# Convolution with preceding group norm on TensorE: all array tiles 32x32 in place of a mix of 64x32 and 32x32

**Profile.** How to read it: one execution, slowest core, us unless ns; L and a number is a source line. 1 busy time by engine, 2 the same in 40 slices (tenths; PEclk the granted TensorE clock), 3 DMA queues, 4 the chain that set the end, 5 groups by cost and what they waited for, 6 DMA issues and landing times.

```text
span 6539.5 us, 167994 instructions
## 1 busy us (share of the span) xinstructions
PE 6236.9 (95%) x74176; PEld 1052.5 (16%) x74176; DVE 1424.5 (22%) x2460; ACT 1711.8 (26%) x1553; POOL 591.4 (9%) x1059
## 2 busy tenths in 40 slices
PE   2999999999999999999999999999999999999999
PEld 0111111111111111111111111111111111111111
DVE  6332113321133101331113311223012331022100
ACT  0222222222222222222222222222222222222222
POOL 0000010000000000000010000100000000000000
PEclk9999999999999999999999999999999999999999
DMA  7665666756566566766666666666666666655454
GB/s 273 219 215 203 218 191 216 226 202 215 191 218 225 199 214 193 217 205 214 223 186 219 205 221 209 200 215 204 219 206 203 213 206 217 207 162 177 154 172 153
DMA packets 334159, 1344.60 MB, mean 206 GB/s; under 512 B 38800, under 2 KB 38928, under 8 KB 301200
## 3 DMA queue, kind: packets, MB, share of 16 engines
q1 hardware_dynamic: 184688, 805.91, 40.8%
q0 software_dynamic: 147456, 536.94, 21.9%
q10 hardware_dynamic: 1824, 0.14, 0.0%
HBM read 805.45 MB, written 536.87 MB: 205 GB/s over the span
## 4 chain that ended last, share of the span: by engine, by line
PE 95%; DVE 2%; issue 1%; DMA 1%; ACT 1%; SPq 0%; DVEq 0%; ACTq 0%; POOL 0%; POOLq 0%
PE conv L395 47%; PE conv L405 45%; PE conv L410 3%; DMA stat_tile<-x_dram 1%; DVE bn_x L602 1%; DVE mv_mid L490 0%; ACT out_tile L344 0%; ACT out_tile L346 0%; DVE wts L541 0%; DVE bn_mid L476 0%; DVE newton L531 0%; DVE x_tile L556 0%; PE conv L371 0%; PE conv L367 0%; SPq L183 0%
## 5 line engine op out<-in xcount | busy, mean ns | idle before, releaser
L410 PE MATMUL conv<-x_tile,wts 32*32 32x512 f32 x24576 | 3334.1, 602 | 0.0
L405 PE MATMUL conv<-x_tile,wts 32*32 32x512 f32 x24576 | 3334.0, 602 | 0.0
L395 PE MATMUL conv<-x_tile,wts 64*32 64x512 f32 x24576 | 3281.4, 604 | 34.9 <-DVE bias L562 34.9
L342 ACT ACTIVATE out_tile<-conv,bias 128x1024 f32<-128x1024 f32 x512 | 570.6, 1114 | 4619.3 <-PE conv L410 4619.3
L476 DVE BATCH_NORM_STATS2 bn_mid<-out_tile 128x6 f32<-128x512 f32 x1024 | 658.7, 685 | 2241.6 <-ACT out_tile L342 1989.6
L468 DVE BATCH_NORM_STATS2 bn_x<-stat_tile 128x6 f32<-128x512 f32 x896 | 550.6, 679 | 2013.8 <-DMA stat_tile<-x_dram 2013.8
L405 PEld LDWEIGHTS conv<-x_tile,wts 32*32 32x32 f32 x24576 | 530.4, 103 | 2591.3 <-issue 2591.3
L395 PEld LDWEIGHTS conv<-x_tile,wts 64*32 64x32 f32 x24576 | 475.9, 105 | 2612.3 <-issue 2612.3
L346 ACT ACTIVATE out_tile<-conv,bias 64x1024 f32<-64x1024 f32 x512 | 569.3, 1112 | 13.1
L344 ACT ACTIVATE out_tile<-conv,bias 64x1024 f32<-64x1024 f32 x512 | 567.4, 1108 | 13.0
L297 POOL DMA_DIRECT2D mid_dram<-out_tile x512 | 273.8, 535 | 2845.6 <-ACT out_tile L342 2319.2
(11 more groups left out here) (48 smaller groups left out, 123.9 us busy)
## 6 DMA issues: line engine op xcount, KB each, us to landing
stat_tile<-x_dram SPq DMA_DIRECT2D x256, 1024.0 KB, 8.8
mid_dram<-out_tile POOLq DMA_DIRECT2D x512, 512.0 KB, 6.7
out_dram<-out_tile POOLq DMA_DIRECT2D x512, 512.0 KB, 5.3
x_tile<-x_dram SPq DMA_DIRECT2D x504, 512.0 KB, 6.0
x_tile<-mid_dram SPq DMA_DIRECT2D x504, 512.0 KB, 4.3
x_tile<-x_dram SPq DMA_DIRECT2D x8, 480.0 KB, 6.6
x_tile<-mid_dram SPq DMA_DIRECT2D x8, 480.0 KB, 6.4
x_tile<-pad_row SPq DMA_DIRECT2D x16, 32.0 KB
```

The lines of the kernel that those rows point to most:

```text
L342: act.activation(out_tile[:, slot, 0], conv[:, parity, 0], ACT.Identity, bias=bias[:, 0:1]).then_inc(evicted, 1)
L395: nc.tensor.matmul(columns_of(parity, i, 2 * h + 1, c), wts[part, WHOLE, kw], rows_of(HALF * h, HALF, 2 * j + i, c, kw), start=(kw == 0), ...
L405: nc.tensor.matmul(columns_of(parity, i, 2 * h, c), wts[part, SPLIT, kw], rows_of(HALF * h, TILE, slot, c, kw), start=first, stop=end)
L410: last = nc.tensor.matmul(columns_of(parity, i, 2 * h, 1 - c), wts[part, SPLIT, kw], rows_of(TILE * q, TILE, above, 1 - c, kw), start=firs ...
```

**Old kernel.**

- median of 3 runs: 6538.94 us
- profiled execution, its own time: 6541.13 us
- its span: 6539.5 us
- mean granted clock of TensorE: 0.984
- PE busy: 6236.9 us (95%)
- VectorE busy: 1424.5 us (22%)
- ScalarE busy: 1711.8 us (26%)
- GpSimd busy: 591.4 us (9%)
- moved: 1344.60 MB, mean 206 GB/s
- chain that ended last: PE 95%, VectorE 2%, DMA 1%, ScalarE 1%

**Task.**

```python
x = normal((8, 8, 1024, 1024))                 # n, c, h, w

def _gn(v, G=4, eps=1e-5):                     # 4 groups of 2 channels, over the whole image
    g = v.reshape(B_, G, C_ // G, H_, W_)
    m = jnp.mean(g, axis=(2, 3, 4), keepdims=True)
    s = jnp.var(g, axis=(2, 3, 4), keepdims=True)
    return ((g - m) / jnp.sqrt(s + eps)).reshape(v.shape)

# conv: 3x3, stride 1, padding 1, 8 -> 8 channels, with bias
x = x + conv(_gn(x), L0_conv_weight) + L0_conv_bias
x = x + conv(_gn(x), L1_conv_weight) + L1_conv_bias
```

**Patch.** The 64x32 matmuls are gone. Each quarter of a block now has a main matmul (its own 32 input partitions) and one from above (the 32 partitions before, for quarter 0 those of the block before), both 32x32. In mid unit, after three taps, the halves exchange: the main matmuls go on to the second half of the columns and those from above to the first. A tap step has 16 matmuls where it had 12 (a unit 96 for 72, by program), and in a step each of the 16 squares of the array is used once. The matmuls that sum the bias change in the same way, 24 for 12 in a pass, and the weights are built accordingly.

```diff
@@ -35,7 +34,8 @@
 SLOTS = 2 * TRIP
 LAST_SLOT = SLOTS - 1
 PASSES = 2 * IMAGES
-WHOLE, SPLIT = range(2)
+MAIN, ABOVE = range(2)
+QUARTERS = P // TILE
 HALVES = SIDE // BANK
 
 RING = 4
@@ -56,10 +56,8 @@
 
 
 
-MEETS_WHOLE = ((2, 0, 0, 2), (3, 0, 1, 1), (4, 0, 2, 0), (5, 1, 3, 0), (6, 2, 3, 0), (7, 3, 3, 0))
-MEETS_MAIN = ((0, 0, 2, 0), (1, 1, 3, 0), (2, 2, 3, 0), (3, 3, 3, 0))
-MEETS_ABOVE = ((2, 0, 0, 2), (3, 0, 1, 1))
-BANDS = 2 * 2 * (len(MEETS_WHOLE) + len(MEETS_MAIN) + len(MEETS_ABOVE))
+MEETS = (((0, 0, 2, 0), (1, 1, 3, 0), (2, 2, 3, 0), (3, 3, 3, 0)), ((2, 0, 0, 2), (3, 0, 1, 1)))
+BANDS = 2 * QUARTERS * sum(len(m) for m in MEETS)
 
 
 def stat_at(g):
@@ -100,7 +98,7 @@
         mid_group = sb("mid_group", [P, GROUPS])
         average = sb("average", [P, P])
         wts = sb("wts", [P, 2, KW, TILE])
-        plain = sb("plain", [P, KW, TILE])
+        plain = sb("plain", [P, 2, KW, TILE])
         bias = sb("bias", [P, 1])
         bn_x = sb("bn_x", [P, STATS * STAT_PARTS, 6])
         bn_mid = sb("bn_mid", [P, MID_PARTS, 6])
@@ -372,12 +364,13 @@
                                  stop=True).then_inc(var_summed, 1)
                 pe.wait_ge(taken_known, p + 1)
                 pe.sem_inc(unit_begun)
-                for j in range(P // TILE):
-                    for kw in range(KW):
-                        last = nc.tensor.matmul(
-                            conv[TILE * j:TILE * (j + 1), 0, 0, GROUPS:GROUPS + 1],
-                            plain[0:HALF, kw], taken[0:HALF, :],
-                            start=(kw == 0), stop=(kw == KW - 1))
+                for j in range(QUARTERS):
+                    for kind in (MAIN, ABOVE):
+                        for kw in range(KW):
+                            last = nc.tensor.matmul(
+                                conv[TILE * j:TILE * (j + 1), 0, 0, GROUPS:GROUPS + 1],
+                                plain[0:TILE, kind, kw], taken[0:TILE, :],
+                                start=(kind == MAIN and kw == 0), stop=(kind == ABOVE and kw == KW - 1))
                 last.then_inc(bias_summed, 1)
 
             def rows_of(first, rows, slot, c, kw):
@@ -388,28 +381,20 @@
                 column = TILE * ((quarter + 2 * i) % 4)
                 return conv[column:column + TILE, parity, i, c * BANK:(c + 1) * BANK]
 
-            def whole(parity, j, c, kw):
-                for i in range(2):
-                    for h in range(2):
-                        part = slice(HALF * h, HALF * (h + 1))
-                        nc.tensor.matmul(columns_of(parity, i, 2 * h + 1, c), wts[part, WHOLE, kw],
-                                         rows_of(HALF * h, HALF, 2 * j + i, c, kw),
-                                         start=(kw == 0), stop=(kw == KW - 1))
-
-            def split(parity, j, c, kw):
+            def add(parity, j, c, kw):
                 first, end = c == 0 and kw == 0, c == 1 and kw == KW - 1
                 for i in range(2):
                     slot = 2 * j + i
-                    for h in range(2):
-                        part = slice(HALF * h, HALF * h + TILE)
-                        nc.tensor.matmul(columns_of(parity, i, 2 * h, c), wts[part, SPLIT, kw],
-                                         rows_of(HALF * h, TILE, slot, c, kw), start=first, stop=end)
-                        q = 1 if h else 3
+                    for q in range(QUARTERS):
                         part = slice(TILE * q, TILE * (q + 1))
-                        above = slot if h else (slot - 1) % SLOTS
-                        last = nc.tensor.matmul(columns_of(parity, i, 2 * h, 1 - c),
-                                                wts[part, SPLIT, kw],
-                                                rows_of(TILE * q, TILE, above, 1 - c, kw),
+                        nc.tensor.matmul(columns_of(parity, i, q, c), wts[part, MAIN, kw],
+                                         rows_of(TILE * q, TILE, slot, c, kw), start=first, stop=end)
+                    for q in range(QUARTERS):
+                        above = (q - 1) % QUARTERS
+                        part = slice(TILE * above, TILE * (above + 1))
+                        last = nc.tensor.matmul(columns_of(parity, i, q, 1 - c), wts[part, ABOVE, kw],
+                                                rows_of(TILE * above, TILE,
+                                                        slot if q else (slot - 1) % SLOTS, 1 - c, kw),
                                                 start=first, stop=end)
                 return last
 
@@ -421,20 +406,13 @@
                 pe.sem_inc(unit_begun)
 
 
-                whole(parity, j, 0, 0)
-                split(parity, j, 0, 0)
-                whole(parity, j, 0, 1)
-                split(parity, j, 0, 1)
-                whole(parity, j, 0, 2)
-                split(parity, j, 0, 2).then_inc(half_added, 1)
-                whole(parity, j, 1, 0)
+                for kw in range(KW):
+                    last = add(parity, j, 0, kw)
+                last.then_inc(half_added, 1)
                 pe.wait_ge(half_added, UNITS * p + TRIP * t + (j + 1))
                 pe.sem_inc(unit_begun)
-                split(parity, j, 1, 0)
-                whole(parity, j, 1, 1)
-                split(parity, j, 1, 1)
-                whole(parity, j, 1, 2)
-                last = split(parity, j, 1, 2)
+                for kw in range(KW):
+                    last = add(parity, j, 1, kw)
                 last.then_inc(conv_done, 1)
 
             pe.wait_ge(setup_loaded, SETUP)
@@ -536,7 +514,7 @@
                 wait_for_all()
                 after_all(dve.tensor_reduce(own_rstd[:, :], picked[:, 1], AX_X, ALU.add))
                 wait_for_all()
-                dve.tensor_scalar(plain[:, :, :], band[:, layer, WHOLE], own_rstd[:, 0:1], None,
+                dve.tensor_scalar(plain[:, :, :, :], band[:, layer], own_rstd[:, 0:1], None,
                                   ALU.mult).then_inc(taken_known, 1)
                 after_all(dve.tensor_scalar(wts[:, :, :, :], band[:, layer], own_rstd[:, 0:1], None,
                                             ALU.mult))
```

More of the change, by code:

```diff
@@ L126, in conv_preact_blocks @@
         constants = sem("constants")
-        CONSTANTS = 1 + 6 + 2 + 2
+        CONSTANTS = 1 + 2 * QUARTERS + 2 + 2
         rows_loaded = [sem(f"rows_loaded{s}") for s in range(SLOTS)]
@@ L266, in _ @@
             pool.wait_ge(constants, 1)
-            for h in range(2):
-                part = slice(HALF * h, HALF * (h + 1))
[L270 to L274, removed]
+            for q in range(QUARTERS):
+                part = slice(TILE * q, TILE * (q + 1))
+                for kind, moved in ((MAIN, CH), (ABOVE, -3 * CH)):
+                    alone(pool.affine_select(ident[part, kind], one[part, :], [[-1, TILE]],
                                              ALU.is_equal, 0.0, moved, 1))
@@ L323, in _ @@
             for layer in range(2):
-                for h in range(2):
[L325 to L330, removed]
+                for q in range(QUARTERS):
+                    for kind in (MAIN, ABOVE):
+                        for met in MEETS[kind]:
+                            load_taps(layer, kind, TILE * q, met)
             def evict(n, g, first_image):
@@ L402, in split @@
                     slot = 2 * j + i
-                    for h in range(2):
-                        part = slice(HALF * h, HALF * h + TILE)
-                        nc.tensor.matmul(columns_of(parity, i, 2 * h, c), wts[part, SPLIT, kw],
-                                         rows_of(HALF * h, TILE, slot, c, kw), start=first, stop=end)
-                        q = 1 if h else 3
-                        part = slice(TILE * q, TILE * (q + 1))
-                        above = slot if h else (slot - 1) % SLOTS
-                        last = nc.tensor.matmul(columns_of(parity, i, 2 * h, 1 - c),
-                                                wts[part, SPLIT, kw],
-                                                rows_of(TILE * q, TILE, above, 1 - c, kw),
+                    for q in range(QUARTERS):
+                        part = slice(TILE * q, TILE * (q + 1))
+                        nc.tensor.matmul(columns_of(parity, i, q, c), wts[part, MAIN, kw],
+                                         rows_of(TILE * q, TILE, slot, c, kw), start=first, stop=end)
+                    for q in range(QUARTERS):
+                        above = (q - 1) % QUARTERS
[3 more added lines that the diff above has]
+                                                        slot if q else (slot - 1) % SLOTS, 1 - c, kw),
                                                 start=first, stop=end)
```

**Effect.** The kernel now needs 38.4% less time.

The kernel after takes 4027.77 us (median of four runs, 4014.63 to 4030.26), the kernel before 6538.98 us beside it: a ratio of 0.6155, 95% interval 0.6142 to 0.6169. That is inside the forecast range.

What follows compares the result with a forecast made beforehand. TensorE, busy 95%, bounds the kernel before; after the change the transfers would: 3880 us for about 1300 MB, 120 us of start and some 200 us at the ends of passes give 4200 us, range 3700 to 5000.

Steps and rivals of the forecast that it cites:

- The cause of the gain: Convolution matmuls: 64x32 and 32x32 ones stream in turn, eight tiles working and eight idle; sixteen equal squares would run together.
- TensorE's new step: Tap step after the change: two passes at 0.45 us make 0.90 to 1.00 us, a unit 5.4 to 6.0 us.
- TensorE's floor of the whole kernel: Whole kernel after the change: 512 units take 2760 to 3070 us; TensorE alone would allow about 3300 us.
- The limit after the change: Whole kernel after the change: the transfers, still 1342 MB, become the limit; ScalarE and VectorE stay below.
- The rate of the transfers: DMA queues: full use would be 334 to 356 GB/s; about 1300 MB at 335 GB/s are 3880 us.
- The fifteen turns from pass to pass: Ends of passes, where little is moved: some 200 us added to the transfer time.
- six steps of 2.01 us: Unit of the kernel before: six tap steps make 12.08 us, and 512 units 6185 us.
- steps of 1.8 us: Tap step if four streams into one group of rows can't run at once: time near 5800 us; no separate chance.
- The way to a slower time: Matmuls overlap no further, each costing as today: 96 for 72 in a unit, about 8600 us; slower given 0.08.
- The fear that four streams into one group of rows can't run at once: Tap step of sixteen squares: it would stay near 1.8 us, the time near 5800 us; no separate chance.

**Why the prediction was right, and which of its terms were off.**

**The cause of the gain: shown.** The forecast read from the timeline that the 64x32 matmuls (the tall ones) and the 32x32 ones (the squares), though on different tiles of the array, streamed in turn, so that half of the array always stood idle, and that squares alone would stream in all sixteen tiles at once. Four measurements carry this. In the kernel after, sixteen squares start within about 0.1 us, and a unit (two blocks, six tap steps) takes 6.74 us where it took 12.06. With these squares put back into the old order of array columns the kernel took 4017.55 us, as good as the 4027.77 of the change itself, so the order was nothing. With the old shapes grouped, so that they changed 4 times in a unit for 12, it took 5939.77 us of 6538.98, and the two shapes still streamed in turn. So changes of shape explain 599 us of the 2511 gained, and with the four that were left some 900 (an estimate at the same 0.15 us for a change); the other 1600 us come from filling the array. With the squares of the old kernel made tall as well (other products, transfers cut) it took 3220.01 us, with a unit of 5.52 us in layer 1. So one shape, whichever, is what fills the array. From pass to pass it was 0.43 us within a shape and 0.54 and more across a change, and the records of the two shapes overlap by at most 0.07 us, where one hands over to the other. The Trainium skill says in "TensorEngine Tiling (Array Packing)", section Key Properties, that changing the tiling mode, "not just tile", drains TensorE, and that different tiles can work in parallel. The traces agree with both.

**TensorE's new step was sized too short.** The forecast said 0.90 to 1.00 us for a tap step and 5.4 to 6.0 us for a unit, two passes at the old distance. The first step of a unit does take 0.86 us, the second 1.07, and a unit takes 6.74. TensorE's floor of the whole kernel was put at about 3300 us; with the transfers cut to 391 MB it is 3822.14 us. What adds the 1.5 us to a unit's 5.2 us of streaming is only narrowed down. Some 0.4 us lie between the last pass of a unit and the first of the next, 0.86 us apart in place of 0.43; all tall, the kernel loses nearly the same there (0.80 us apart) and, in layer 1, nothing elsewhere. The other 1.1 us lie in the steps behind the first. They don't shrink with the columns: with 256 in place of 512 a unit took 4.3 to 4.6 us, which is 1.7 to 2.0 above its streaming. That time also shows that giving out the 192 pairs of weight load and matmul doesn't need 35 ns each. All squares and all tall differ in the number of matmuls (96 and 48 in a unit), in the shape and in how many write to one group of array columns at once (four and two); no run separates these, so the cause of the 1.1 us stays open.

**The limit after the change was only half right.** The forecast had the transfers set the whole time. They set seven of sixteen passes, those of layer 0 of the first seven images: 7.6 us a unit, against 6.74 when the transfers are cut, and still 7.2 to 7.4 us with two thirds of the matmuls left out. In the other nine passes TensorE is the limit: a unit takes 6.74 us with all transfers and with few. In layer 1 of the first seven images, at a DMA share of 1.00, the two are nearly even, since with two thirds of the matmuls left out a unit there still took 6.4 to 6.5 us. The last image has no next image whose statistics are loaded beside it and runs at 6.74 us in both layers. These loads alone don't make the difference between the layers, as layer 1 has them too (14 tiles of 1 MB in 208 us, against 16 in 235).

**The rate of the transfers was sized too low.** The forecast scaled moderate loads up to a full DMA share and got 334 to 356 GB/s; it used 335. A pass of layer 0 moved 341 GB/s, close to that, but one of layer 1 moved 377, and with two thirds of the matmuls left out the whole kernel averaged 361 GB/s (1344.55 MB in 3724.7 us). So the transfers need at most 3724 us and not 4200. The two errors have opposite signs: TensorE was slower than thought, the transfers faster, and the measured 4028 us lie above both floors, 3822 and 3724 us, since the layers have different limits. That 4200 came within 4% of it is therefore in part luck. The fifteen turns from pass to pass took 349 us with one unit in each, so some 250 us of sums; the forecast took 200. Two of its sums are slightly off, without weight: six steps of 2.01 us are 12.06 and not 12.08 us, and steps of 1.8 us would make about 5900 and not 5800 us.

**What it did not need.** The way to a slower time, each matmul costing what it did so that 96 for 72 make 8600 us, didn't come: a record lasts 605 ns as before (602), and one third more of them fit into 0.56 of the unit's time. The fear that four streams into one group of rows can't run at once, so that a step stays near 1.8 us, fell too: the sixteen squares that start within about 0.1 us are four to each group, and a step takes 1.12 us on average.

**What to carry to other kernels.**

When small matmuls are packed into tiles of the array, look in the timeline whether those on different tiles really overlap: here two shapes in turn used half of it, and one shape for all took the unit from 12.06 to 6.74 us although it needs a third more matmuls. Grouping the shapes is a cheap partial measure (9% here). Once a bound of 95% is halved, cost the next one by stage, with the transfers cut and with the matmuls cut: here the two floors (3822 and 3724 us) lie 3% apart in the sum, and each was the limit of other passes.

**What the runs showed of the hardware that was not expected.**

- Fewer and taller matmuls streamed more closely here: 16 tiles filled by eight 64x32 matmuls gave a unit of 5.52 us, by sixteen squares 6.74, at the same columns streamed and a granted clock of 1.00 in both. Whether the number, the shape or the writes to one group of columns matter was not tried.
- Where TensorE waited for transfers in most units, the granted clock was low. With two thirds of the matmuls left out and all transfers kept, TensorE waited 406 times in 512 units for a load, 3.3 us on average; the clock averaged 0.675 over the run, between its levels of 1.2 and 2.4 GHz, with PE busy 49% and its records at 905 ns on average for 605. The kernel after, with PE busy 87%, kept 0.967. "TensorE: Matmul & The Clock Gate" of the Trainium skill says in its section on HAM oscillation that waits for transfers between short bursts throttle the engine again. This run agrees. The longer records count as busy time, so at the lower clock the 49% overstate what the matmuls would need at the full one.
- The two layers move about the same bytes for a unit (341 GB/s for 7.6 us, 377 for 6.74), yet layer 1, which reads the intermediate in one piece and stores rows to eight channel planes, reached 377 GB/s at full share, and layer 0, which gathers rows over eight channel planes and stores to the intermediate in one piece, 341 at a share of 0.96. Why was not tried.
